# Score matmuls of 32 rows in four row groups, with a fixed order of work over fixed banks

## The edit

Keys are written whole: the high part of a chunk of 128 channels in one array, the low part in another, each with the first 362 context rows (half 0) and the last 362 (half 1). The second half is projected with a copy of the key weights whose 64-channel halves are swapped, so that the same head lies 64 partitions further on. Queries are loaded in the same two forms without zeros. Scores are made for a pair of heads at once, by 12 matmuls of 32 rows on four row groups and four banks. The transposed context has two copies, so that its filling runs up to two batches ahead. All else goes through banks 4 to 7 in the order of the table `PLAN`; the loop begins at batch -2 and has no start of its own. Four of the six value evictions move to ScalarE, and the staging copy of the keys goes. In the token part the order of loads changes, the store of x1 comes a group later, and three bias rows come through DRAM. The raw weights of layer 0 share buffers with the context, and GpSimd makes the swapped copy of the key weights.

```diff
@@ fold_phase, GpSimd
+            natural, turned = (w[:].rearrange("p h c (i o n) -> p (h c) i o n", o=2, n=64) for w in (keep.wk_hl, keep.wk_turned))
+            for o in range(2):
+                nc.gpsimd.tensor_copy(turned[:, :, :, o], natural[:, :, :, 1 - o].bitcast(F32)).then_inc(turned_ready, 1)
@@ attention_phase
+    PLAN = (("f5", 1, 1), ("p15", -1, 2), ("q15", -1, 3), ("k0", 1, 0), ("k1", 1, 2), ("f0", 2, 3),
...
-        cT = s.sb("a_cT", [P, 2, TC, M], F32R)
-        kt = [s.sb(f"a_kt{i}", [P, PAIRS, M], F32R) for i in range(2)]
+        qn = [s.sb(f"a_qn{i}", [P, 2, 2, DC, N], F32R) for i in range(2)]
+        cT = [s.sb(f"a_cT{i}", [P, 2, TC, M], F32R) for i in range(2)]
+        kt = [s.sb(f"a_kt{i}", [P, 2, DC, 2, SW], F32R) for i in range(2)]
...
@@ TensorE, scores
-                wait(pe, exp_done, b.n * HEADS + h - 1)
-                for n in range(2):
-                    at0 = (2 * (h % 2) + n) * BANK
-                    m0 = n * (MH - 1)
-                    for hl in range(2):
-                        last = nc.tensor.matmul(ps[0:N, at0:at0 + SW], qm[b.par][:, hl, h, :],
-                                                kt[b.par][:, h // 2, m0:m0 + SW], start=hl == HI, stop=hl == LO)
+                wait(pe, exp_done, b.n * HEADS + 2 * p)
+                c = p // 2
+                for x, y in PASSES:
+                    for half in range(2):
+                        for odd in range(2):
+                            r = (DH * (2 * (p % 2) + odd) + 64 * half) % P
+                            at0 = (2 * odd + half) * BANK
+                            last = nc.tensor.matmul(ps[0:N, at0:at0 + SW], qn[b.par][r:r + DH, half, x, c, :],
+                                                    kt[b.par][r:r + DH, y, c, half, :],
+                                                    start=(x, y) == (HI, HI), stop=(x, y) == (LO, HI))
@@ TensorE, one batch (its beginning)
+                score(b, 0)
+                fill(nxt, 5)
+                turn(prev, 15)
+                keys(nxt, 0)
+                keys(nxt, 1)
+                fill(far, 0)
+                turn(b, 0)
+                fill(far, 1)
+
+                score(b, 1)
...
@@ ScalarE, keys
-                nc.scalar.activation(kw[:, buf, 0:cols], bank(n, first)[:, 0:cols], ACT.Identity, bias=keep.bk0[:, i:i + 1]).then_inc(kw_ready, 1)
-                act.wait_ge(kw_ready, step + 1)
-                for r in range(2):
-                    nc.scalar.activation(kt[b.par][0:64, 2 * i + r, m0:m0 + cols], kw[64 * r:64 * r + 64, buf, 0:cols],
-                                         ACT.Copy).then_inc(k_hi, 1)
+                nc.scalar.activation(kt[b.par][:, HI, c, half, :], landing(f"k{n}")[:, 0:SW], ACT.Identity,
+                                     bias=(keep.bk0, keep.bk0_turned)[half][:, c:c + 1]).then_inc(k_hi, 1)
@@ VectorE, keys
-                for r in range(2):
-                    dve.wait_ge(k_hi, (b.n * NK + k_before(n)) * 2 + r + 1)
-                    last = nc.vector.tensor_tensor(
-                        kt[b.par][64:P, 2 * i + r, m0:m0 + cols], kw[64 * r:64 * r + 64, k_before(n) % 2, 0:cols],
-                        kt[b.par][0:64, 2 * i + r, m0:m0 + cols].bitcast(F32), ALU.subtract)
+                nc.vector.scalar_tensor_tensor(out=kt[b.par][:, LO, c, half, :], in0=landing(f"k{n}")[:, 0:SW],
+                                               scalar=(keep.bk0, keep.bk0_turned)[half][:, c:c + 1],
+                                               in1=kt[b.par][:, HI, c, half, :].bitcast(F32),
+                                               op0=ALU.add, op1=ALU.subtract).then_inc(k_ready, 1)
@@ tokens_phase, loads of a group
             def group(g, first=False, last=False):
-                wait(sp, x_stored, g * 16)
-                rows = io.x.rearrange("b n d -> (b n) d")[bass.ds(g * TOK, TOK), :]
-                sp.dma_start(xb[:], rows.rearrange("(i p) d -> p i d", p=P)).then_inc(x_loaded, 16)
-                if not last:
-                    load_at(g + 1)
-                for j in range(2, FC):
+                for j in range(2 if first else 4, FC):
                     load_w1(g, j)
                     if first:
                         load_w2(j)
+                    if j == 5 and not first:
+                        store_x1(g - 1)
+                    if 5 <= j < 5 + DC and not last:
+                        load_at(g + 1, j - 5)
+                    if 7 <= j < 7 + TG:
+                        load_x(g, j - 7)
                 if not last:
-                    for j in range(2):
+                    for j in range(4):
                         load_w1(g + 1, j)
```

More of the change, by code:

```diff
@@ L533, in attention_phase, with moved, there @@
     PAIRS, QUADS = HEADS // 2, HEADS // 4
[L534 to L552, removed]
+    FILLS = 2 * TC
+    AV = TB * N
+    assert M % 2 == 0 and SW % 2 == 0 and MT == 6 and PAIRS == 8 and FILLS == 6 and DC == 4
+    KEYS = ((0, 0), (1, 0), (0, 1), (1, 1), (2, 0), (2, 1), (3, 0), (3, 1))
+    NK = len(KEYS)
+    ACT_VALUES, DVE_VALUES = (0, 1, 3, 5), (2, 4)
+    CHUNK_KEYS = [1 + max(n for n, (c, half) in enumerate(KEYS) if c == chunk) for chunk in range(DC)]
+    PLAN = (("f5", 1, 1), ("p15", -1, 2), ("q15", -1, 3), ("k0", 1, 0), ("k1", 1, 2), ("f0", 2, 3),
[9 rows of a table added]
+    PLACE = {what: n for n, (what, ahead, bank) in enumerate(PLAN)}
+    FIRST_BANK = 4
     def rows_of(t):
         return LAST if t == MT - 1 else P
+    def moved(b, steps):
+        while steps > 0:
+            b, steps = b.next(), steps - 1
+        while steps < 0:
+            b, steps = b.prev(), steps + 1
+        return b
+    def there(b):
+        return not isinstance(b.n, int) or 0 <= b.n < B
     with ExitStack() as ctx:
@@ L575, in attention_phase, with landing, turned_half, sums_of @@
         ps = s.psum("a_ps", [P, 8 * BANK])
[L576 to L583, removed]
+        def landing(what):
+            n = FIRST_BANK + PLAN[PLACE[what]][2]
+            return ps[:, n * BANK:(n + 1) * BANK]
+        def turned_half(h, n):
+            return landing(f"{'pq'[n]}{h}")
+        def sums_of(q):
+            return landing(f"w{q}")[:, 0:N]
+        def spread_of(q):
+            return landing(f"w{q}")[:, P:P + N]
         def scores(buf):
@@ L609, in all_batches @@
         def all_batches(eng, batch):
-            batch(Batch(0, 0), first=True)
-            batch(Batch(0, 1))
-            with eng.Fori(1, B // 2 - 1) as pair:
+            for early in (Batch(-1, 0), Batch(-1, 1), Batch(0, 0), Batch(0, 1)):
+                batch(early)
+            with eng.Fori(1, B // 2 - 2) as pair:
                 batch(Batch(pair, 0))
                 batch(Batch(pair, 1))
-            batch(Batch(B // 2 - 1, 0))
-            batch(Batch(B // 2 - 1, 1), last=True)
+            for late in range(B - 4, B + 1):
+                batch(Batch(late // 2, late % 2))
@@ L621, in load_ctx @@
             def load_ctx(b):
-                wait(sp, filled, (b.n - 1) * 2 * FILLS)
+                if not there(b):
+                    return
+                wait(sp, filled, (b.n - 1) * FILLS)
                 load_context(sp, io, keep, b)
             def load_q(b):
-                wait(sp, scores_done, (b.n - 1) * HEADS)
+                if not there(b):
+                    return
+                wait(sp, scores_done, (b.n - 1) * PAIRS)
                 for hl in range(2):
[L628 to L633, removed]
+                    src = keep.q_dram[hl, :, bass.ds(b.n * N, N)].rearrange("(c p) n -> p c n", p=P)
+                    dst = qn[b.par][:].bitcast(F32)
+                    sp.dma_start(dst[:, 0, hl], src).then_inc(q_loaded[b.par], 16)
+                    sp.dma_start(dst[0:64, 1, hl], src[64:P]).then_inc(q_loaded[b.par], 16)
+                    sp.dma_start(dst[64:P, 1, hl], src[0:64]).then_inc(q_loaded[b.par], 16)
             def store(b):
+                if not there(b):
+                    return
                 sp.wait_ge(at_ready, (b.n + 1) * QUADS)
@@ L638, in store, with batch, wait_landing, fill @@
                              at[:, b.par]).then_inc(stored[b.par], 16)
-            def batch(b, first=False, last=False):
-                if not isinstance(b.n, int) or b.n + 2 < B:
-                    load_ctx(b.next().next())
-                if not last:
[L644 to L649, removed]
+            def batch(b):
+                if not isinstance(b.n, int) or b.n >= -1:
+                    load_ctx(moved(b, 3))
+                load_q(b.next())
+                store(b.prev())
             all_batches(sp, batch)
-            store(Batch(B // 2 - 1, 1))
             for par in range(2):
                 sp.wait_ge(stored[par], 16 * (B // 2))
[L655 to L658, removed]
         @block.tensor
         def _(pe):
-            def fill(b, k, n, first=False):
-                out = bank(2 * k + n, first)
-                if k == 0 and n == 0:
+            def wait_landing(b, what):
```

(239 more changed lines are left out.)

338 lines of the change are left out of this document (139 added, 199 removed), and 9 rows, old and new, of the table PLAN.

## The program it belongs to

```python
# x: (32, 100, 512), ctx: (32, 722, 384); layer 0: 16 heads of 32
q = heads(x @ Wq + bq); k = heads(ctx @ Wk + bk); v = heads(ctx @ Wv + bv)
scores = einsum('bhqd,bhkd->bhqk', q * 32 ** -0.5, k)
attn = einsum('bhqk,bhkd->bhqd', softmax(scores), v)
out = attn.reshape(B, 100, 512) @ Wo + bo
h = layernorm(out) * ln_g + ln_b
x1 = x + out + gelu(h @ W1 + b1) @ W2 + b2
# layer 1: one head of 512, layer norms of x1 and ctx before its projections
x = x1 + softmax(q1 @ k1.T) @ v1 @ Wd.T + bd
```

## The kernel as it stood

| what | value |
|---|---|
| time, median of 3 runs | 3197.12 us (3190.88 to 3198.78) |
| the profiled execution's own time | 3205.38 us |
| its span in the trace | 3203.6 us |
| granted clock of TensorE, mean | 0.966 |
| TensorE busy | 2972.8 us, 93% |
| VectorE busy | 1908.2 us, 60% |
| ScalarE busy | 1788.6 us, 56% |
| GpSimd busy | 254.7 us, 8% |

### One profiled run, no edit

One profiled execution on the slowest core, in us unless ns is written; L12 is line 12 of the kernel. 1 busy time (PEld: TensorE's weight loads), 2 busy tenths in 40 slices (PEclk: granted clock), 3 DMA queues, 4 the chain that ended last, 5 costly groups with the idle time before them and its releaser, 6 DMA issues. The chain is left out here.

```text
span 3203.6 us, 66371 instructions
## 1 busy us (share of the span) xinstructions
PE 2972.8 (93%) x23460; PEld 2633.0 (82%) x23460; DVE 1908.2 (60%) x3733; ACT 1788.6 (56%) x3826; POOL 254.7 (8%) x345
## 2 busy tenths in 40 slices
PE   7989999999999999999999996989898989589999
PEld 5878888888888888888888885878787878479998
DVE  4347767776676676677666775453535353366664
ACT  2546666666666666666666663423232323167775
POOL 0000000000000000000000001021112111122222
PEclk8989999999999999999999998999999999789999
DMA  7731211111111212111111103231312121355552
GB/s 240 243 94 28 55 29 49 34 41 43 39 45 31 52 28 55 29 48 35 39 45 39 31 14 108 80 89 49 73 53 72 54 70 40 87 157 160 159 159 72
DMA packets 238098, 229.76 MB, mean 72 GB/s; under 512 B 131186, under 2 KB 197106, under 8 KB 237298
## 3 DMA queue, kind: packets, MB, share of 16 engines
q1 hardware_dynamic: 237812, 225.89, 25.1%
HBM read 175.88 MB, written 49.96 MB: 70 GB/s over the span
## 5 line engine op out<-in xcount | busy, mean ns | idle before, releaser
L897 DVE TENSOR_REDUCE a_nmax<-a_ps 100x1 f32<-100x722 f32 x512 | 464.8, 908 | 243.7 <-PE a_ps L709 239.6
L822 ACT ACTIVATE a_pr<-a_ps,a_nmax 100x722 f32<-100x722 f32 x512 | 442.7, 865 | 29.1 <-DVE a_nmax L897 21.6
L692 PE MATMUL a_ps<-a_cT,wk_hl 128*128 128x384 f32 (+1 forms) x2304 | 445.2, 337 | 1.1 <-DVE a_cT L872 1.1
L695 PE MATMUL a_ps<-wv_hl,a_cT 128*128 128x512 f32 (+1 forms) x1728 | 445.8, 402 | 0.0
L815 ACT ACTIVATE a_pT<-a_ps 128x300 f32<-128x300 f32 x512 | 211.5, 413 | 334.8 <-PE a_ps L721 330.8
L692 PEld LDWEIGHTS a_ps<-a_cT,wk_hl 128*128 128x128 f32 x2304 | 374.9, 189 | 5.1 <-DVE a_cT L872 1.4
L721 PE MATMUL a_ps<-ident,a_pr 100*128 100x100 f32 (+1 forms) x3072 | 353.7, 251 | 5.5 <-ACT a_pr L822 5.4
L695 PEld LDWEIGHTS a_ps<-wv_hl,a_cT 128*128 128x128 f32 (+1 forms) x1728 | 301.8, 183 | 68.0
L1136 PE MATMUL t_ring<-t_zT,t_w 128*128 128x320 f32 x1920 | 302.8, 314 | 31.4 <-DVE t_w L1269 31.4
L1136 PEld LDWEIGHTS t_ring<-t_zT,t_w 128*128 128x128 f32 x1920 | 295.6, 193 | 39.7 <-ACT t_h L1226 26.7
L721 PEld LDWEIGHTS a_ps<-ident,a_pr 100*128 100x128 f32 (+1 forms) x3072 | 310.8, 139 | 19.9 <-ACT a_pr L822 9.1
(11 more groups left out here) (157 smaller groups left out, 4007.6 us busy)
## 6 DMA issues: line engine op xcount, KB each, us to landing
cn<-in_ctx_dram SPq DMA_DIRECT2D x32, 960.0 KB
b_cn<-in_ctx_dram SPq DMA_DIRECT2D x32, 960.0 KB
t_w_raw<-W_scaled SPq DMA_DIRECT2D x80, 256.0 KB, 2.7
queries<-q_q_hl SPq DMA_DIRECT2D x16, 800.0 KB, 5.7
wq_hl<-queries SPq DMA_DIRECT2D x128, 100.0 KB, 2.3
a_qm<-queries SPq DMA_DIRECT2D x128, 100.0 KB, 2.6
folded_queries<-t_wide SPq DMA_DIRECT2D x10, 960.0 KB, 12.6
b_tq<-folded_queries SPq DMA_DIRECT2D x64, 150.0 KB
```

The costliest lines, as they stand in the source:

```text
L692: last = nc.tensor.matmul(out[:, 0:cols], keep.wk_hl[:, x, k, P * i:P * (i + 1)], cT[:, y, k, m0:m0 + cols], **flags)
L695: last = nc.tensor.matmul(out[0:rows_of(i), :], cT[:, x, k, P * i:P * i + rows_of(i)], keep.wv_hl[:, y, k, :], **flags)
L822: nc.scalar.activation(pr[:, h % 4, :].rearrange("n (c m) -> n c m", c=2), scores(h % 2), ACT.Exp, bias=nmax[:, b.par, h:h + 1], accum_out ...
L897: nc.vector.tensor_reduce(nmax[:, b.par, h:h + 1], scores(h % 2), AX.XY, ALU.max, negate=True).then_inc(max_ready, 1)
```

## Expected

The prediction took TensorE to bound the first attention, where the change mostly acts, and summed 3197 - 262 (scores) + 32 (stalls) + 10 (start) - 25 (token part) = 2952 us, between 2880 and 3050.

## Timing with the edit

The edit saved 5.5% of the run time.

The changed kernel takes 3021.44 us (median of 4, 3017.86 to 3022.53) against 3197.95 us, a ratio of 0.9448 (95% interval 0.9434 to 0.9462): 176 us less. Its profiled execution has a span of 3020.4 us and a mean granted clock of 0.96.

A forecast was written before the change was run, and what follows sets the result against it.

The forecast's parts named there:

- the row groups run four at a time, as the column groups of the value matmuls do: First attention's scores: four matmuls on different row groups go in the time of one, 24 sets a batch at about 220 ns.
- scores fall from 13.5 to 5.3 us a batch, 262 us in all: First attention: 64 score matmuls a batch at 212 ns become 24 sets at about 220 ns, 8.2 us less a batch.
- VectorE and ScalarE stay below TensorE: First attention: both lose key evictions and staging copy work, staying at some 31 to 33 us of the new 47 a batch.
- 1 us a batch, 32 us, for stalls: First attention: 32 us given back, as a pair's four banks are freed only by the second exponential and the others are fixed.
- the start costs 10 us: Start of the first attention: now a ramp over the same banks, costing some 10 us.
- the token part gains 25 us, as the reordered loads remove the wait for the scaled weights: Token part: reordered loads mostly remove the 31.4 us of waits for scaled weights at group bounds, 25 us less.
- The way to the other side: First attention: row groups run one after another, 6.9 us more a batch, 220 us in all, about 3430 us; one chance in fifteen.

## Review

### Why the prediction's range held, and which of its steps missed

The forecast was 2952 us, between 2880 and 3050; the kernel took 3021 us, 176 us less than before where 245 were forecast. The direction and the mechanism held, and two terms were mis-sized by more than the sum shows.

**The main cause of the outcome.** Between the two profiled executions, 183 us apart, the first attention took 134 us less and the token part 55; some 6 us are lost at the start, between the phases and behind them. In the attention the score products of two heads took 1.32 us of TensorE's stream as eight matmuls of 128 rows and take 0.68 us as twelve of 32 rows on four row groups, as they run four at a time. With all twelve on one row group a block takes 2.16 us and the kernel 3462 us, so the gain hangs on the row groups. It seems to hang on the new order over its banks as well, though the new blocks were not run in the old order: in the kernel before, with half of its score matmuls left out (0.66 us a head down to 0.33), the time fell by 20 us, and by 75 us where both sides had no loop, though 169 us of matmuls were gone. There the key projection started 0.05 us behind VectorE's copy out of the one projection bank. With two of the three score passes left out of the changed kernel, 85 us left its blocks and 60 us the time. So cheaper scores count for less than half of their price in the old order and for more than two thirds in the new one with its four banks. How much of the new order's part is owed to the banks and how much to the lighter VectorE and ScalarE was not tried apart.

**Step: the row groups run four at a time, as the column groups of the value matmuls do.** Right. A set of four costs 0.165 us (from blocks of one and of three sets, 0.35 and 0.68 us) where one matmul in a single row group costs 0.18. The Trainium skill, "TensorE: Matmul & The Clock Gate", section "Measured speedup vs the span model", has 3.07 times for four row tiles of 512 columns; here a whole block is 2.16 / 0.68 = 3.2 times faster, with its fixed part inside.

**Step: scores fall from 13.5 to 5.3 us a batch, 262 us in all.** This is the term that failed, at both ends. The 212 ns of an old matmul was busy time over count. The notes on the profile before call that the cost in a stream, and here it is not: a group's busy time ends with a tail in which the next group is already under way, once in four matmuls, and it made 0.82 us out of a stream cost of 0.66. An old matmul costs 165 ns and a batch's scores 10.6 us. At the other end the blocks are 5.4 us a batch, near the forecast by luck: a set costs 165 ns and not 220, but 0.18 us a block is fixed and was not foreseen. Changing into row groups and back costs more outside the block: six transposes take 0.61 us ahead of one and 0.51 behind it in place of 0.46, and 0.2 us for each of eight blocks are 1.6 us a batch. So the price fell by 10.6 - 5.4 - 1.6 = 3.6 us a batch, 115 us in place of 262. The Trainium skill, "TensorEngine Tiling (Array Packing)", section "Key Properties", says that changing the tiling mode drains TensorE; the trace agrees, with 0.15 us more for the transposes ahead of row tiles and, in both kernels, ahead of the value matmuls of 32 columns.

**Step: VectorE and ScalarE stay below TensorE.** Right: in 400 us of the first attention they are busy for 245 and 243 us, TensorE for 381.

**Step: 1 us a batch, 32 us, for stalls.** The size was near by luck, as the place was wrong. It was put down to the pair's banks; the waits for a freed bank are 15.8 us in 1200 us after and 20.4 us before. The loss came at the turn of the loop: TensorE stands still 3.5 us at each of 12 turns, where it stood 2.3 us at each of 13 before, and in ten of them it then works for some 7 us at a granted clock of 0.50, the 1.2 GHz level, where it mostly did so for 3 us or not at all before. Written out without a loop, the changed kernel is 66 us faster and the old one 38 us, so that 28 us of the gain were given back there. The Trainium skill, "Runtime: NRT & Kernel Launch", section "Instruction fetch mechanics", has a taken branch to code outside the fetched window wait for a fetch; the traces agree, as the stalls are gone without the loop (none in 1200 us) while straight code of the same length runs on. In one turn (611 to 614.5 us) the only DMA traffic of the stall is one packet of 16 KB in a queue of kind "instruction", and each of the 12 stalls holds one such packet:

```profile
q8 instruction: 1, 0.02, 2.1%
```

That points to the fetch as the cause of the stall; no run varied the fetch alone.

**Step: the start costs 10 us.** Too much: the first transpose of the spread inverses, which comes once for four heads, starts at 236.8 us in place of 235.4, 1.4 us later.

**Step: the token part gains 25 us, as the reordered loads remove the wait for the scaled weights.** Mis-sized, right in kind. With the new token part alone the kernel before is 53 us faster. The wait for the scaled weights at group bounds, 31.4 us, was priced at 25; missed were the waits for the split output (14.8 us down to 5.1) and the granted clock, 0.95 in the token part before and 0.97 to 0.98 after.

**The way to the other side,** 3430 us if the row groups ran one after another, came near what was then measured with one row group, 3462 us, and its price was high on both sides: 212 ns a matmul, where 165 (old) and 180 (on one row group) were measured.

So two misses partly cancelled: the score term was 147 us too large and the token term 30 too small. With the terms as measured, the sum is a gain of 115 + 55 - 28 - 1 = 141 us, where 176 came. The rest, some 35 us, fits waits of the old order that no term held: its score block ahead of a context transpose took 1.36 us in place of 0.66 twice a batch, 45 us in all, and the new order has a smaller wait of its own ahead of such transposes. With both kernels written out without a loop, from start to start over 24 batches, the score blocks with such waits fell from 12.2 to 5.5 us a batch, the transposes of the exponentials grew from 7.9 to 9.4, and all other work of TensorE stayed at 33.2 and 33.4. The waits were not tried alone.

### What to carry to other kernels

Price a matmul by the distance from one group's start to the next, not by busy time over count: the tail is counted once a group, and here it was a fifth of the price. Before making an operation on the bounding engine cheaper, leave half of it out and time that: a kernel whose other waits just fit behind it gives little back until its banks and its order change too (here 20 of 169 us, and 75 without the loop). And look at the turn of a loop, at its stall and at the granted clock behind it: here 12 turns cost 66 us, more than a third of what the whole change gained.

### What the runs showed of the hardware

- Four matmuls of 32 rows and 362 columns on four row groups and four banks go in 0.165 us; on one row group each takes 0.18 us. Going from full-width work into row groups costs about 0.15 us in the six transposes ahead (0.46 to 0.61 us) and 0.18 us within the block.
- With four batches in a turn of the loop in place of two, TensorE stalls twice at a turn, 3.4 and 2.6 us in the one shown, five matmuls apart. The kernel before, with half of its score matmuls left out and its body of two batches, stalls twice at most of its turns as well. The longer body saved 35 us with seven turns fewer, 4.9 us each, and no loop at all 66 us with 12 fewer, 5.5 us each.
- After stalls of TensorE of 1.9 to 2.8 us (13 turns of the kernel before) the granted clock stayed at 1.00 in five turns, read 0.50 for some 3 us in seven and for some 7 us in one; after stalls of 3.2 to 3.7 us (12 turns of the changed kernel) it read 0.50 for some 7 us in ten and for 3 us in two. Over 400 to 1600 us it reads 0.99 with the short stalls, 0.97 with the long ones, and 1.00 with none.
